# A mixture-of-experts layer: the output projection ahead of the experts, whose rows are added to the output by an adding transfer

### What does this kernel compute?

```python
x = x + attention(xn) @ wo + bo + ffn(xn)          # x: 1 x 4096 x 512, float32
# ffn(xn) = xn + shared expert + routed experts; each token chooses 4 of E = 32 experts
buf = zeros(E, CAP + 1, 512).at[expert, place].set(x[token])[:, :CAP]      # CAP = 256 tokens an expert
y = (silu(buf @ w_gate) * (buf @ w_up)) @ w_down                            # hidden width F = 352
out = zeros(T, 512).at[token].add(y[expert, place] * weight)                # choices past CAP are dropped
```

### Which lines change?

The output phase now comes ahead of the expert phase and writes attention, base and biases to the output. `wo` is loaded and split during attention, and the first attention and base blocks are loaded there. The weights and token rows of the first two experts are loaded in the output phase. The table holds a weight beside each token number. Each expert's rows are scaled by ScalarE as they leave PSUM and added to rows of the output in DRAM by an indirect transfer that adds. ScalarE makes the high parts of gate and up, VectorE the low parts; GpSimd only issues transfers. The adds of one expert start after those of the expert before have landed.

```diff
@@ attention_phase
+                        if u == NB:
+                            act.wait_ge(wo_loaded, 16)
+                            act.activation(wo[:, 0], raw_wo[:, :, :], ACT.Copy).then_inc(wo_hi, 1)
...
+                    if step == ("comb", NB):
+                        pool.wait_ge(wo_hi, 1)
+                        pool.tensor_tensor(wo[:, 1], raw_wo[:, :, :], as_f32(wo[:, 0]), ALU.subtract).then_inc(wo_lo, 1)
...
+                    if step == ("comb", N_U - 2):
+
+                        att_rows = t["att_v"].rearrange("(c p) (b n) -> b p c n", p=P, n=BLK)
+                        for b in range(2):
+                            sp.wait_ge(z_stored[b], 16 * TB * (N_U - NB + b + 2) // 2)
+                            sp.dma_start(kept["att"][:, b], att_rows[b]).then_inc(kept[f"att_loaded{b}"], 16)
@@ shared_phase
+                        pool.tensor_copy(tok[k][:, 0:1], kept["token"][:, bass.ds(i, 1)]).then_inc(idx_set, 1)
+                        pool.tensor_copy(as_f32(tok[k][:, 1:2]), kept["weight"][:, k, bass.ds(i, 1)]).then_inc(idx_set, 1)
@@ expert_phase
-                def low_in(it, i):
-
-                    for g in range(2):
-                        pool.wait_ge(in_hi[g], 2 * it + i + 1)
-                        pool.tensor_tensor(w_in[:, i, 1, g], raw_in[:, i, g], as_f32(w_in[:, i, 0, g]),
-                                           ALU.subtract).then_inc(in_lo, 1)
...
+                def add_rows(e):
+                    i = e % 2
+                    for c in range(SC):
+                        pool.tensor_copy(to[i * SC + c][:, :], table[:, e:e + 1, c, 0]).then_inc(to_set, 1)
+                    pool.wait_ge(to_set, e * SC + SC)
+                    pool.wait_ge(y_taken, e * SC + 2 * SC)
+                    if e > 0:
+
+                        pool.wait_ge(added, e * 16 * SC)
+                    pool.sem_inc(landed, 1)
+                    for c in range(SC):
+                        pool.indirect_dma_start(
+                            out=out_rows, out_offset=bass.IndirectOffsetOnAxis(ap=to[i * SC + c][:, 0:1], axis=0),
+                            in_=y[:, i, c], in_offset=None, bounds_check=S - 1, oob_is_err=False, compute_op=ALU.add,
+                        ).then_inc(added, 16)
+
+                for e in range(E):
+                    if e + 2 < E:
+                        gather(e + 2)
+                    add_rows(e)
+                pool.wait_ge(added, 16 * SC * E)
...
+                        act.wait_ge(landed, e + 2)
+                        act.sem_inc(kept["passed_act"], 1)
+                        for c in range(SC):
+                            act.activation(y[:, i, c], ps_y[:, c], ACT.Copy,
+                                           scale=as_f32(table[:, bass.ds(e, 1), c, 1])).then_inc(y_taken, 1)
...
-                def high_gate(it, i):
-                    e = 2 * it + i
-                    dve.wait_ge(in_loaded[i][0], 16 * it + 16)
-
-                    dve.wait_ge(y_done, e + 1)
-                    dve.tensor_copy(w_in[:, i, 0, 0], raw_in[:, i, 0]).then_inc(in_hi[0], 1)
+                def low_in(it, i, g):
+                    dve.wait_ge(in_hi[g], 2 * it + i + 1)
+                    dve.tensor_tensor(w_in[:, i, 1, g], raw_in[:, i, g], as_f32(w_in[:, i, 0, g]),
+                                      ALU.subtract).then_inc(in_lo, 1)
...
-                            if f == 0 and more:
-                                high_gate(it + i, 1 - i)
+                            if f < 2 and more:
+                                low_in(it + i, 1 - i, f)
@@ output_phase (vector; the gathers, the identity matmul and the four weighted sums are gone)
+                    for k in range(TB):
+                        if b + 1 < NB:
+                            low(b + 1, k)
+                        dve.wait_ge(o_done, b * TB + k + 1)
+                        dve.tensor_tensor(acc[:, b % 2, k], ps_z[(b * TB + k) % (2 * TB)][:, :], base[:, b % 2, k],
+                                          ALU.add).then_inc(rows_done, 1)
@@ build
-        expert_phase(nc, t, kept)
         output_phase(nc, t, kept)
+        expert_phase(nc, t, kept)
```

More of the change, by code:

```diff
@@ L26 @@
 FS = 1408
+SC = CAP // P
 BLK = 512
@@ L676, in attention_phase @@
         ps_s = ps("at_ps_s", [P, BLK])
+        raw_wo = sb("at_raw_wo", [P, KC, D])
+        wo, table = kept["wo"], kept["table"]
+        wo_loaded = sem("at_wo_loaded")
+        wo_hi = sem("at_wo_hi")
+        wo_lo = sem("at_wo_lo")
+        table_loaded = sem("at_table_loaded")
         masks_loaded = sem("at_masks_loaded")
@@ L851, in _ @@
                                          z_sb[g * HD:(g + 1) * HD, u % 2]).then_inc(z_stored[u % 2], 16)
+                    if step == ("comb", 2):
+                        sp.dma_start(raw_wo[:, :, :], t["wo"].rearrange("(c p) n -> p c n", p=P)).then_inc(wo_loaded, 16)
+                        with nc.allow_non_contiguous_dma(reason="64 KB, once"):
+                            sp.dma_start(table[:, :, :, :].rearrange("p e c a -> p e (c a)"),
+                                         t["slot_token"].bitcast(U32).rearrange("(e p c) a -> p e (c a)", e=E, c=SC)).then_inc(table_loaded, 16)
+                        base_rows = t["base"].rearrange("(b t p) d -> b p t d", p=P, t=TB)
+                        for b in range(2):
+                            sp.dma_start(kept["base"][:, b], base_rows[b]).then_inc(kept[f"base_loaded{b}"], 16)
+                    if step == ("comb", N_U - 2):
+                        att_rows = t["att_v"].rearrange("(c p) (b n) -> b p c n", p=P, n=BLK)
+                        for b in range(2):
+                            sp.wait_ge(z_stored[b], 16 * TB * (N_U - NB + b + 2) // 2)
+                            sp.dma_start(kept["att"][:, b], att_rows[b]).then_inc(kept[f"att_loaded{b}"], 16)
+                sp.wait_ge(table_loaded, 16)
+                sp.wait_ge(wo_lo, 1)
                 for i in range(2):
@@ L1101, in _ @@
                 link(dve.tensor_copy(kept["scatter_to"][:, :, :], slot[:, :, :]))
[L1103 to L1106, removed]
                 for k in range(TOPK):
-                    link(dve.tensor_tensor(kept["weight"][:, k], late[:, k], best[:, :, k], ALU.mult))
+                    link(dve.tensor_copy(kept["weight"][:, k], best[:, :, k]))
 def shared_phase(nc, t, kept):
@@ L1125, in shared_phase @@
         idx = [sb(f"sh_idx{k}", [P, 1], U32) for k in range(TOPK)]
-        tok = [sb(f"sh_tok{k}", [P, 1], I32) for k in range(TOPK)]
+        tok = [sb(f"sh_tok{k}", [P, 2], I32) for k in range(TOPK)]
         ps_h = [ps(f"sh_ps_h{i}", [P, 2, BLK]) for i in range(2)]
@@ L1308, in expert_phase @@
     with ctx:
-        raw_in = sb("ex_raw_in", [P, 2, 2, KC, F])
-        raw_out = sb("ex_raw_out", [P, 2, FC, D])
+        raw_in, raw_out, table, x = kept["raw_in"], kept["raw_out"], kept["table"], kept["x"]
         w_in = sb("ex_w_in", [P, 2, 2, 2, KC, F], F32R)
         w_out = sb("ex_w_out", [P, 2, 2, FC, D], F32R)
-        table = sb("ex_table", [P, E, SC], U32)
         idx = [sb(f"ex_idx{i}", [P, 1], U32) for i in range(2 * SC)]
-        x = [sb(f"ex_x{i}", [P, D]) for i in range(2 * SC)]
+        to = [sb(f"ex_to{i}", [P, 1], U32) for i in range(2 * SC)]
         xT = sb("ex_xT", [P, 2, KC, CAP], F32R)
@@ L1323, in expert_phase @@
         ps_y = ps("ex_ps_y", [P, SC, D])
-        table_loaded = sem("ex_table_loaded")
-        in_loaded = [[sem(f"ex_in_loaded{i}_{g}") for g in range(2)] for i in range(2)]
-        out_loaded = [sem(f"ex_out_loaded{i}") for i in range(2)]
+        in_loaded = [[kept[f"in_loaded{i}_{g}"] for g in range(2)] for i in range(2)]
+        out_loaded = [kept[f"out_loaded{i}"] for i in range(2)]
         in_hi = [sem(f"ex_in_hi{g}") for g in range(2)]
@@ L1331, in expert_phase @@
         idx_set = sem("ex_idx_set")
-        x_loaded = [sem(f"ex_x_loaded{i}") for i in range(2 * SC)]
+        x_loaded = [kept[f"x_loaded{i}"] for i in range(2 * SC)]
         turned = sem("ex_turned")
@@ L1342, in expert_phase @@
         y_taken = sem("ex_y_taken")
[L1343 to L1350, removed]
+        to_set = sem("ex_to_set")
+        added = sem("ex_added")
+        landed = sem("ex_landed")
+        out_rows = t["out"].rearrange("a s d -> (a s) d")
         w_src = [t[name].rearrange("e (c p) f -> e p c f", p=P) for name in ("w_gate", "w_up")]
@@ L1368, in load @@
                     sp.dma_start(raw_out[last_rows, i, FC - 1], t["w_down"][e, (FC - 1) * P:F, :]).then_inc(out_loaded[i], 16)
[L1370 to L1377, removed]
@@ L1379, in work @@
-                def work(it, last):
-                    for i in range(2):
-                        if not last:
-                            load(it + 1, i)
-                        e = 2 * it + i
[L1384 to L1392, removed]
+                with sp.Fori(0, ITS) as it:
+                    for i in range(2):
+                        load(it + 1, i)
@@ L1425, in work @@
```

(194 more changed lines are left out.)

77 lines of the change are left out of this document (30 added, 47 removed).

### What does the profiler show before the change?

How to read it: one execution, slowest core, us unless ns; L and a number is a source line. 1 busy time by engine, 2 the same in 40 slices (tenths; PEclk the granted TensorE clock), 3 DMA queues, 4 the chain that set the end, 5 groups by cost and what they waited for, 6 DMA issues and landing times. The chain is left out here.

```text
span 4309.5 us, 66438 instructions
## 1 busy us (share of the span) xinstructions
PE 3922.2 (91%) x23044; PEld 2443.3 (57%) x23076; DVE 2630.1 (61%) x4486; ACT 1697.6 (39%) x3109; POOL 2186.1 (51%) x1979
## 2 busy tenths in 40 slices
PE   5996499999949999999999999999999997888867
PEld 4775388888834444444444444444444446787755
DVE  6775522222237666676667667776776655777756
ACT  1111100000005555555555555555555563343410
POOL 4443555100005556655665566555655564555566
PEclk9998699999969999999999999999999998999988
DMA  4666211111020011111111111111101005565578
GB/s 175 238 228 231 91 40 40 59 59 40 10 82 5 22 31 30 34 29 31 30 36 31 29 29 35 31 32 29 36 27 31 26 5 179 189 200 196 191 268 288
DMA packets 234522, 365.55 MB, mean 85 GB/s; under 512 B 42368, under 2 KB 125568, under 8 KB 232192
## 3 DMA queue, kind: packets, MB, share of 16 engines
q1 hardware_dynamic: 197680, 281.54, 19.8%
q0 software_dynamic: 19456, 50.42, 3.7%
q10 hardware_dynamic: 17120, 30.09, 2.1%
HBM read 243.85 MB, written 118.06 MB: 84 GB/s over the span
## 5 line engine op out<-in xcount | busy, mean ns | idle before, releaser
L756 POOL TENSOR_TENSOR at_both<-at_ex 128x512 f32<-128x512 f32 x1120 | 1364.8, 1234 | 963.8 <-ACT at_ex L728 961.1
L778 DVE TENSOR_REDUCE at_part_max<-at_ps_a 128x1 f32<-128x512 f32 (+3 forms) x2304 | 1358.6, 639 | 564.1 <-PE at_ps_a L871 499.9
L728 ACT ACTIVATE at_ex<-at_ps_b 128x512 f32<-128x512 f32 (+1 forms) x2304 | 1207.4, 585 | 809.0 <-PE at_ps_b L893 533.7
L871 PE MATMUL at_ps_a<-at_k,at_q 98*128 98x512 f32 (+3 forms) x2304 | 948.5, 414 | 62.2 <-DVE at_max_row L795 31.5
L893 PE MATMUL at_ps_b<-at_q,at_k 100*128 100x512 f32 (+1 forms) x2304 | 986.5, 432 | 17.2 <-DMA at_q<-at_max_row 7.6
L893 PEld LDWEIGHTS at_ps_b<-at_q,at_k 100*128 100x128 f32 x2304 | 439.4, 191 | 501.6 <-issue 288.1
L913 PE MATMUL at_ps_o<-at_ex,at_v 128*32 128x512 f32 (+1 forms) x4608 | 612.4, 587 | 0.4 <-POOL at_both L756 0.4
L871 PEld LDWEIGHTS at_ps_a<-at_k,at_q 98*128 98x128 f32 x2304 | 447.7, 194 | 181.0 <-DVE at_part_max L778 40.5
L1270 PE MATMUL sh_ps_h<-sh_fT,kept_shared_in 128*128 128x512 f32 x2112 | 495.6, 391 | 23.8 <-DMA sh_fT<-scratch_fT_part 23.8
L1270 PEld LDWEIGHTS sh_ps_h<-sh_fT,kept_shared_in 128*128 128x128 f32 x2112 | 398.3, 189 | 107.6 <-DMA sh_fT<-scratch_fT_part 24.7
L1222 DVE TENSOR_TENSOR sh_hid<-sh_ps_h,sh_gate 128x512 f32<-128x512 f32 x88 | 60.9, 692 | 539.6 <-ACT sh_gate L1203 539.6
(11 more groups left out here) (167 smaller groups left out, 3866.2 us busy)
## 6 DMA issues: line engine op xcount, KB each, us to landing
at_q<-scratch_q_part SPq DMA_DIRECT2D x384, 64.0 KB
at_k<-scratch_k_part SPq DMA_DIRECT2D x384, 64.0 KB
ex_raw_in<-in_w_gate SPq DMA_DIRECT2D x32, 704.0 KB, 4.3
ex_raw_in<-in_w_up SPq DMA_DIRECT2D x32, 704.0 KB, 6.0
scratch_fT_part<-pr_fT SPq DMA_DIRECT2D x8, 2048.0 KB, 17.6
scratch_q_part<-pr_qk_part SPq DMA_DIRECT2D x16, 1024.0 KB, 5.3
scratch_k_part<-pr_qk_part SPq DMA_DIRECT2D x16, 1024.0 KB, 8.1
sh_fT<-scratch_fT_part SPq DMA_DIRECT2D x8, 2048.0 KB, 8.7
```

Source lines behind the costliest of these rows:

```text
L728: act.activation(ex[:, pair % P_SLOTS, b % 2, c0:], ps_b[b % 3][:, c0:], ACT.Exp).then_inc(b_free, 1)
L756: pool.tensor_tensor(both[:, s, c0:], ex[:, s, 0, c0:], ex[:, s, 1, c0:], ALU.add).then_inc(both_done, 1)
L778: dve.reduce_max(part_max[:, i % TB, k0 // MAXW:k0 // MAXW + 1], ps_a[a % A_SLOTS][:, 0:width], AX.X).then_inc(a_free, 1)
L871: mm = pe.matmul(bank[:, 0:width], q[g][0:R_MAX, i * P:(i + 1) * P], k[g][0:R_MAX, k0:k0 + width], start=True, stop=not diagonal)
```

### How fast was the old version?

| what | us |
|---|---|
| median of 3 runs | 4310.68 (4310.36 to 4314.21) |
| the profiled execution, its own time | 4311.29 |
| its span | 4309.5 |
| TensorE matmul busy in the span | 3922.2 (91%) |
| VectorE, ScalarE, GpSimd busy | 2630.1, 1697.6, 2186.1 |

### Did it help?

| | before | after |
|---|---|---|
| median, us | 4310.52 (4309.79 to 4314.21, 4 runs) | 4138.64 (4137.57 to 4140.28, 4 runs) |
| span of the profiled execution, us | 4309.5 | 4136.9 |

What follows compares the result with a forecast made beforehand. TensorE was taken to pace the experts, with stalls behind VectorE, and gathers plus VectorE's chain the output phase. Terms -66 - 86 - 3 + 15 = -140 gave 4171, plus 4 for collisions: 4175 us, range 4140 to 4265.

Steps and rivals of the forecast that it cites:

- Experts: Expert stretch: taking subtractions off GpSimd removes TensorE's stalls, 32 x 2.1, some 66 us less; period near 14.5 us, not 16.6.
- Output phase: Output phase, 191 us behind four gathers and four VectorE steps a tile: put at 105 us, 86 less.
- My 88 us for the 384 matmuls at full rate: Output phase: twelve matmuls took 2.75 us when TensorE ran freely, so 32 tiles make 88 us.
- Fills: Ahead of the first expert: early loads shorten the fill, a second seam costs most of that back; 3 us less.
- a second seam: Added seam between phases: costs back most of what early loads gain on the fill, leaving 3 us less.
- Tail: End of the kernel: the last adding transfer lies bare, 12 us more.
- work moved into attention: Attention: work moved there adds 3 us.
- The 4 us added for collisions: Whole kernel: 4 us added to the forecast time of 4171 us for what collides.
- The adding transfers: Each expert's 512 KB of adds: up to four times the plain store's about 1.5 us is free; must land within two periods.
- The feared way to a slower kernel: Experts: adding rows takes over 20 us each, one waiting for another; at 22 us, near 4400 us; slower overall 0.15.

### Why was the prediction right in direction and too small?

The kernel fell from 4310.5 to 4138.6 us. Two causes carry it. The experts gained 78.8 us because GpSimd no longer subtracts beside VectorE: with the new split of the weights alone, and all else as before, the kernel took 4224.6 us. The output phase went from 190.8 to 99.8 us. Of these 91 us, 37 came from three of the four gathers and three of the four weighted sums of each tile when both were taken out together (4273.5 us); neither was worth much alone. The other 54 us are read from the traces, for the most part without a run of their own.

**Experts, forecast 66 us less, measured 78.8.** The mechanism was right: VectorE's cast and subtraction of 256 columns ended only when GpSimd's 3.2 us subtraction ended, and TensorE waited for them; after the change the cast takes 0.30 us, not 1.48, and the wait is gone. The term was mis-sized. I counted the wait, 2.1 us an expert, and nothing behind it. In ten of fifteen experts with a wait of 2.7 us the next twelve matmuls took 4.4 to 4.6 us instead of 3.05; the granted clock of these stretches was 0.95 to 0.97 and is 1.00 after. Six useless matmuls in the wait, with everything else as before, removed all slow groups and took 15.5 us from first to last expert. TensorE's waits for VectorE from 3580 to 4095 us add up to 63.8 us, and with this 15.5 us they make the size of the gain. Smaller terms nearly cancel. After the change TensorE waits 11.3 us anew, in 14 experts in which ScalarE loads its function table twice. Against that, one more old wait of 3.35 us went, and each wait had cost about 0.3 us beyond its length: experts followed each other in 15.32 us with a wait of 1.46 us and quick matmuls, and do so in 13.55 us without a wait. The rest of the change costs the experts 5 us: 437.0 us from first to last, 432.0 with the split alone, where such new waits lasted 0.26 us each and not 0.78.

The Trainium skill, "SBUF — State Buffer", section "Who interferes with whom", says that VectorE and GpSimd share a pair of ports, which the instruction that starts first holds to its end, and that a cast, or an operation with both inputs in SBUF, can be blocked so. The trace agrees: beside GpSimd's subtractions the cast took 3.08 us and the subtraction 3.32 us, where they take 0.29 and 0.43 us without a neighbour. The product that reads PSUM took 0.42 us also when it began 0.7 us into GpSimd's work (at 4087.37 and 4086.68 us of the kernel before).

**Output phase, forecast 86 us less, measured 91.0.** The size was nearly right, the reason half wrong. I put its length down to four gathers as well as four sums for each tile. With one gather of four it stayed at 180.2 us from the first matmul (179.5 before); with one sum of four it took 167.3; with one of each 142.4. VectorE's sums and the block seams were the limit, with the gathers just under it, one every 1.30 us; whether issuing or moving them set that pace, with the transfer engines at 95%, was not told apart. From 142.4 to the 96.6 us after, the traces point to the identity matmul, with which a tile takes TensorE 3.6 us and not 2.8, some 27 us for 32 tiles, and to the seams, 12.8 us of waits; no run took these alone. All 384 projection matmuls took 109.7 us there and take 89.5 us after. The last 8 us lie ahead of the phase's first matmul, 11.3 us before and 3.2 after. My 88 us for the 384 matmuls at full rate held.

**Fills, forecast 3 us less, measured 13.6.** I expected a second seam between phases to cost back most of what the early loads gain; that step failed. Attention to output phase took 3.35 us and the start of the experts 5.90, together 9.25 against 22.84. Without the early loads the changed kernel took 4149.6 us, so they give 11 us in all. In the trace of that run, an execution 14 us longer than the changed kernel's, the start of the experts took 14.3 us, so 8.4 us belong to this term; the rest shortens the start of the output phase, 8.8 us there and 3.2 with early loads. The forecast also left out the split of the weights: the old fill held 6.3 us of GpSimd's first subtractions, and with the new split alone it fell from 22.84 to 18.7 us.

**Tail, forecast 12 us more, measured 7.8**, and **work moved into attention, forecast 3 us more, measured 3.0.** The second agreement is partly luck: in the five runs that change the kernel before only behind attention, attention's end lay between 3561.7 and 3564.2 us, against 3562.15 and 3565.11 here. The 4 us added for collisions did not appear.

**The adding transfers.** Forecast: they cost nothing as long as they take less than four times the engine time of the plain store they replace. They took about 3.9 us of engine time an expert, some 2.6 times the store's 1.5 us (an estimate), and landed in 5.2 us, well inside the 14.10 us period. The feared way to a slower kernel, over 20 us an expert because one expert's adds hold up the next, did not come about. The Trainium skill, "DMA: Bandwidth & Descriptors", section "Rules for kernel authors", says of an accumulating DMA that it "reads its destination and writes it later", which goes with a cost above that of a plain store; the figures are from this case's traces.

So the signs of the terms held, the reason given for the output phase held only in half, and two gains were sized too small: the experts' by 13 us, because the slow matmuls behind the waits were put at nothing, and the fills' by 11 us, because the second seam did not cost the early loads back. With the smaller misses the time fell 1.4 us under the range.

### What carries over to other kernels?

Price a wait of TensorE at more than its length: read how long the matmuls behind it take, and compare them with the same matmuls that did not wait. When a phase looks bound by one thing, look for the next limit just below it: here three gathers of four alone were worth nothing, three sums of four alone 12 us, both 37. A heavy elementwise operation on GpSimd is not free for VectorE; see whether VectorE's short operations end just as GpSimd's long one does.

### What did the runs show of the hardware?

- In the experts twelve 128x512 matmuls took 3.04 to 3.07 us behind waits of 1.34 and 1.46 us, and 4.38 to 4.61 us in ten of fifteen cases behind waits of 2.7 us. With six spare matmuls in each wait, none of 30 such groups took more than 3.07 us. Why five were spared was not found.
- An indirect add of 256 KB to DRAM rows kept GpSimd 1.62 us and landed in 5.2 us; a gather of the same size kept it 1.18 us and landed in 4.1 us.
- GpSimd can be the one held up: its copy of one column of indices averaged 286 ns in the experts before and 756 ns after, when VectorE runs the 1408-column subtractions. Of four such copies from 3906 to 3925 us after, three (0.60, 0.61 and 1.13 us) ended 0.04 to 0.05 us after such a subtraction; the fourth, of 0.75 us, stood beside none. TensorE did not wait for them.
